# Rows of the scan and routing weights of the experts copied by DMA from DRAM instead of being spread by matmuls

### What does this kernel compute?

```python
# state space: 512 channels, 16 states each; u is the convolved, silu'd input
dt = softplus(x_ssm[..., -1:] * dt_w[:, 0] + dt_b)
def step(h, inp):
    dt_t, B_t, C_t, u_t = inp
    dA = jnp.exp(dt_t[..., None] * A)
    h = dA * h + (dt_t * u_t)[..., None] * B_t[:, None, :]
    y_t = jnp.sum(h * C_t[:, None, :], axis=-1) + D_param * u_t
    return (h, y_t)
...
# experts: c_e is the token's routing weight for this expert
h = silu(g) * u
acc = acc + h @ w_d.T * c_e[:, None]
```

### Which lines change?

The step sizes and the driven inputs are stored to DRAM, and for each group one DMA reads 8 rows of 512 values and writes each to 16 partitions. There are two such DMAs for a group, of 128 x 512 values of 4 bytes, all issued by SyncE. The step sizes land in the decay buffers, and the exponential works in place; the driven inputs land in six new SBUF buffers. The B rows stay in PSUM. The splitting of both quantities is gone from ScalarE and GpSimd. The freed PSUM bank gives the next chunk's work a bank of its own (`PRE`), and many places in the turn are moved. In the experts' layer the weights are kept as f32 in DRAM, and for each item two DMAs write a weight row of 512 tokens to the partitions of its expert, in a ring of six buffers; the matmul is gone.

```diff
-    DECAYS = 6
+    DECAYS = 8
+    DRIVEN = 6
...
+                def store_steps(k):
+                    sp.wait_ge(s_dt, k + 1)
+                    sp.dma_start(rows_of(steps_d)[:, :, k * CHUNK:(k + 1) * CHUNK], v[:]).then_inc(s_dtd, 16)
...
+                def load_rows(src, dst, K):
+                    k, s, i, j = K // GROUPS_A, K % GROUPS_A // PER_SLICE, K % PER_SLICE // 4, K % 4
+                    first = s * P + 32 * j + GROUP * i
+                    channels = src[first:first + GROUP, k * CHUNK:(k + 1) * CHUNK].rearrange("d (o t) -> d o t", o=1).broadcast_to([GROUP, N, CHUNK])
+                    return sp.dma_start(dst, channels)
+
+                def load_steps(K):
+                    if K % GROUPS_A == 0:
+                        sp.wait_ge(s_dtd, 16 * (K // GROUPS_A + 1))
+                    if K >= DECAYS:
+                        sp.wait_ge(s_scan, K - DECAYS + 1)
+                    load_rows(steps_d, decay[:, K % DECAYS, :], K).then_inc(s_dtr[K % DECAYS], 16)
+
+                def load_driven(K):
+                    if K % PER_SLICE == 0:
+                        sp.wait_ge(s_dud[K % GROUPS_A // PER_SLICE], 16 * (K // GROUPS_A + 1))
+                    if K >= DRIVEN:
+                        sp.wait_ge(s_drive, K - DRIVEN + 1)
+                    load_rows(driven_d, driven[:, K % DRIVEN, :], K).then_inc(s_ur[K % DRIVEN], 16)
...
                 def drive(K):
-                    dve.wait_ge(s_uf, K + 1)
                     c = K // GROUPS_A
+                    dve.wait_ge(s_ur[K % DRIVEN], 16 * (K // DRIVEN + 1))
...
-                    dve.tensor_tensor(banks[:, U + K % 3, :], banks[:, U + K % 3, :], b_rep[:, c % 2, :], ALU.mult).then_inc(s_drive, 1)
+                    if K >= 2:
+                        dve.wait_ge(s_scan, K - 1)
+                    dve.tensor_tensor(banks[:, DRIVE + K % 2, :], driven[:, K % DRIVEN, :], banks[:, B_ROWS + c % 2, :], ALU.mult).then_inc(s_drive, 1)
...
-                            m = pe.matmul(banks[:, DT + K_dt % 2, :], pick[rows, i, :], (dt_hi, dt_lo)[part][rows, s, :], start=part == 0, stop=part == 1)
...
-                            m = pe.matmul(banks[:, U + K_u % 3, :], pick[rows, i, :], (du_hi, du_lo)[part][rows, s, :], start=part == 0, stop=part == 1)
...
+                def load_routing(r, m):
+
+                    b, c, k3 = m // HALF, m % HALF // BLOCKS, m % BLOCKS
+                    first = k3 * P
+                    while first < (k3 + 1) * P:
+                        e = first // INTER
+                        end = min((e + 1) * INTER, (k3 + 1) * P)
+                        src = routing[bass.ds(r * (2 * PER) + b * PER + e, 1), c * CHUNK:(c + 1) * CHUNK]
+                        sp.dma_start(c_ring[first - k3 * P:end - k3 * P, m % HELD, :], src.broadcast_to([end - first, CHUNK])).then_inc(s_c[m % HELD], 16)
+                        first = end
...
-                    dve.tensor_tensor(hid[:, m % 2], gu[:, m % 2], banks[:, 4 + m % 2, :], ALU.mult).then_inc(s_hid, 1)
+                    dve.wait_ge(s_c[m % HELD], r * (32 * USES) + 32 * (m // HELD + 1))
+                    dve.tensor_tensor(hid[:, m % 2], gu[:, m % 2], c_ring[:, m % HELD, :], ALU.mult).then_inc(s_hid, 1)
...
-                    pe.matmul(banks[:, 4 + m % 2, :], row_sel[:, k3 * P:(k3 + 1) * P], c_rows[:, b, cols], start=True, stop=True).then_inc(s_uc, 1)
```

More of the change, by code:

```diff
@@ L71, in state_space_and_mlp @@
     AHEAD = 4
-    DECAYS = 6
+    DECAYS = 8
+    DRIVEN = 6
     HELD = 3
-    DT, U, Y, WORK = 0, 2, 5, 6
+    HISTORY_SLOTS = (6, 10, 13, 17)
+    TAP_SLOTS = (7, 8, 9, 11, 12, 13, 14, 15, 16, 18, 19, 20)
+    ADD_SLOTS = (8, 9, 10, 12, 13, 14, 15, 16, 17, 19, 20, 21)
+    GATE_SLOTS = (23, 24, 31, 32, 39, 40, 47, 48)
+    UP_SLOTS = (27, 28, 35, 36, 43, 44, 51, 52)
+    LIN_SLOTS = (28, 29, 36, 37, 44, 45, 52, 53)
+    DRIVE, B_ROWS, PRE, Y, WORK = 0, 2, 4, 5, 6
+    steps_d = nc.dram_tensor("step_sizes", (E, T), F32).ap()
+    driven_d = nc.dram_tensor("driven_inputs", (E, T), F32).ap()
     with ExitStack() as ctx:
@@ L146, in state_space_and_mlp @@
-        s_dtf = sem("dt_filled"); s_exp = sem("decay"); s_uf = sem("u_filled"); s_drive = sem("drive"); s_scan = sem("scan"); s_keep_h = sem("h_last"); s_gated = sem("gated")
-        s_skip = sem("skip"); s_ysum = sem("ysum"); s_yz = sem("yz"); s_op = sem("op"); s_res = sem("res"); s_st = sem("st"); s_mv = sem("mv"); s_pool = sem("pool_norm")
+        s_xp = sem("xp"); s_rows = sem("rows_hi_lo"); s_repp = sem("rep_part"); s_B = sem("B"); s_C = sem("C"); s_v = sem("v"); s_soft = sem("soft"); s_dt = sem("dt")
@@ L148, in state_space_and_mlp @@
+        s_du = sem("du"); s_dtd = sem("dt_stored"); s_dud = [sem(f"du_stored{s}") for s in range(EK)]
+        s_dtr = [sem(f"dt_rows{n}") for n in range(DECAYS)]; s_ur = [sem(f"u_rows{n}") for n in range(DRIVEN)]; s_exp = sem("decay"); s_drive = sem("drive"); s_scan = sem("scan"); s_keep_h = sem("h_last"); s_gated = sem("gated")
+        s_skip = sem("skip"); s_ysum = sem("ysum"); s_yz = sem("yz"); s_op = sem("op"); s_res = sem("res"); s_mv = sem("mv");
         s_ln = sem("ln"); s_x1 = sem("x1"); s_x1T = sem("x1T"); s_x1f = sem("x1f"); s_gp = sem("gate_part"); s_gate = sem("gate"); s_lp = sem("lin_part"); s_hid = sem("hid")
@@ L176, in _, with store_driven @@
                         sp.dma_start(dst, src).then_inc(s, 16)
+                def store_steps(k):
+                    sp.wait_ge(s_dt, k + 1)
+                    sp.dma_start(rows_of(steps_d)[:, :, k * CHUNK:(k + 1) * CHUNK], v[:]).then_inc(s_dtd, 16)
+                def store_driven(S):
+                    k, s = S // EK, S % EK
+                    sp.wait_ge(s_du, S + 1)
+                    sp.dma_start(rows_of(driven_d)[:, s, k * CHUNK:(k + 1) * CHUNK], du[:, S % 2, :]).then_inc(s_dud[s], 16)
+                def load_rows(src, dst, K):
[15 more added lines that the diff above has]
+                    load_rows(driven_d, driven[:, K % DRIVEN, :], K).then_inc(s_ur[K % DRIVEN], 16)
+                store_steps(0)
+                for s in range(EK):
+                    store_driven(s)
+                for K in range(ALL):
+                    k, at = K // GROUPS_A, K % GROUPS_A
+                    if k + 1 < CHUNKS and at == 48:
+                        store_steps(k + 1)
+                    if k + 1 < CHUNKS and at in (50, 52, 54, 56):
+                        store_driven((k + 1) * EK + (at - 50) // 2)
+                    load_steps(K)
+                    load_driven(K)
             @block.gpsimd
@@ L246, in _ @@
                         add_tap(0, e, tap)
-                step_times_u(0)
-                rest_of_dt(0)
-                rest_of_du(0)
+                for s in range(EK):
+                    step_times_u(s)
                 def turn(c):
+                    pre = c + 1 < CHUNKS
                     for u in range(64):
@@ L254, in turn @@
                             gate_pair(c * 32 + u // 2)
[L255 to L266, removed]
+                        if pre and u in (41, 43, 45, 47):
+                            step_times_u((c + 1) * EK + (u - 41) // 2)
+                        if pre and u in ADD_SLOTS:
+                            n = ADD_SLOTS.index(u)
                             add_tap(c + 1, n // 3, n % 3)
[L268 to L271, removed]
+                        if c >= 2 and u == 3:
+                            root(c - 2, 1)
+                        if c and u == 16:
                             root(c - 1, 0)
@@ L299, in normalise, with features, history @@
                     i.then_inc(s_xn, 1)
[L301 to L308, removed]
+                def features(k, d, bank=PRE):
+                    if k >= 2 and d == 0:
+                        act.wait_ge(s_zp, (k - 1) * EK)
+                    act.wait_ge(s_xnT, k * DK + d + 1)
+                    act.activation(featT[:, k % 2, d, :], banks[:, bank, :], ACT.Copy, scale=norm_w[:, d:d + 1]).then_inc(s_featT, 1)
+                def history(k, e, bank=PRE):
                     act.wait_ge(s_inp, k * EK + e + 1)
@@ L393, in layer_norm @@
                 def layer_norm(k, layer, signal):
-                    act.wait_ge(s_ln, k * 2 + layer + 1)
+                    act.wait_ge(s_ln, (k * 2 + layer + 1) * 4)
                     for j in range(CT):
@@ L418, in _ @@
                 act.wait_ge(s_in, 16 * len(in_loads))
-                features(0)
+                for d in range(DK):
+                    features(0, d, WORK + d)
                 for e in range(EK):
-                    history(0, e)
+                    history(0, e, WORK + e % 2)
                     for tap in range(TAPS - 1):
@@ L446, in turn @@
                             make_decay(K)
-                        for s in range(EK):
-                            S = c * EK + s + 1
-                            if S < EK * CHUNKS:
-                                at = (4, 20, 36, 54)[s]
-                                if u == at:
```

(173 more changed lines are left out.)

334 lines of the change are left out of this document (96 added, 238 removed).

### What did one profiled run look like?

How to read it: one execution, slowest core, us unless ns; L and a number is a source line. 1 busy time by engine, 2 the same in 40 slices (tenths; PEclk the granted TensorE clock), 3 DMA queues, 4 the chain that set the end, 5 groups by cost and what they waited for, 6 DMA issues and landing times. The chain is left out here.

```text
span 1836.3 us, 22789 instructions
## 1 busy us (share of the span) xinstructions
PE 1504.8 (82%) x8025; PEld 833.6 (45%) x8025; DVE 1053.8 (57%) x1520; ACT 812.4 (44%) x1135; POOL 611.6 (33%) x479
## 2 busy tenths in 40 slices
PE   3477787888888878977389998999917999999997
PEld 1122232234323522445343534343316888888786
DVE  3477886777677778622836272642455444444345
ACT  4556545653656344321058575767702222222221
POOL 4269566645764555402000000000004222322223
PEclk8576577989788977888799998999958999999998
DMA  4000000000000000000000000000001000000001
GB/s 154 0 1 1 0 1 1 1 1 1 1 1 0 1 1 1 1 1 19 0 2 1 2 1 4 1 2 2 2 30 63 28 28 27 27 26 1 1 0 46
DMA packets 14977, 21.86 MB, mean 12 GB/s; under 512 B 2417, under 2 KB 11505, under 8 KB 14865
## 3 DMA queue, kind: packets, MB, share of 16 engines
q1 hardware_dynamic: 14864, 20.42, 3.3%
HBM read 17.93 MB, written 2.49 MB: 11 GB/s over the span
## 5 line engine op out<-in xcount | busy, mean ns | idle before, releaser
L532 DVE TENSOR_TENSOR_SCAN h<-decay,h_last,banks 128x512 f32<-128x512 f32 x256 | 327.6, 1280 | 31.3 <-ACT decay L286 1.4
L1077 ACT ACTIVATE probs<-banks 128x1024 f32<-128x1024 f32 (+3 forms) x320 | 268.9, 894 | 151.0 <-PE banks L1398 98.9
L194 POOL TENSOR_TENSOR h<-h,c_rep 128x1024 f32<-128x1024 f32 x128 | 301.9, 2358 | 90.8 <-DVE h L532 83.2
L286 ACT ACTIVATE decay<-banks,a_rep 128x512 f32<-128x512 f32 x256 | 173.3, 687 | 316.1 <-PE banks L695 315.5
L1593 POOL TENSOR_TENSOR h_lo<-e_hid,h_hi 128x512 fp32r<-128x512 f32 x96 | 124.3, 1295 | 300.6 <-ACT h_hi L1617 300.6
L695 PE MATMUL banks<-dt_hi,pick 32*128 32x512 f32 x256 | 133.5, 588 | 88.6 <-DVE h L532 35.7
L1609 ACT ACTIVATE silu<-banks 128x512 f32<-128x512 f32 x96 | 57.4, 598 | 332.8 <-PE banks L1727 332.8
L522 DVE TENSOR_TENSOR banks<-banks,b_rep 128x512 f32<-128x512 f32 x256 | 174.2, 681 | 52.7 <-PE banks L701 52.4
L1647 DVE TENSOR_TENSOR gu<-silu,banks 128x512 f32<-128x512 f32 x96 | 66.0, 688 | 226.9 <-PE banks L1734 226.9
L1395 PE MATMUL banks<-qT,kT 128*128 128x512 bf16 (+3 forms) x640 | 167.7, 360 | 33.7 <-issue 20.1
L695 PEld LDWEIGHTS banks<-dt_hi,pick 32*128 32x128 f32 x256 | 50.1, 216 | 257.7 <-issue 156.4
(11 more groups left out here) (241 smaller groups left out, 2839.4 us busy)
## 6 DMA issues: line engine op xcount, KB each, us to landing
gu_raw<-in_gu_wT_dram SPq DMA_DIRECT2D x8, 768.0 KB, 4.5
down_raw<-in_down_wT_dram SPq DMA_DIRECT2D x8, 384.0 KB, 5.0
x_tok<-in_x_dram SPq DMA_DIRECT2D x4, 512.0 KB, 7.7
out_dram<-x_tok SPq DMA_DIRECT2D x4, 512.0 KB, 3.0
in_wT<-in_in_wT_dram SPq DMA_DIRECT2D x1, 1024.0 KB, 5.8
h<-in_w2T_dram SPq DMA_DIRECT2D x1, 1024.0 KB, 7.2
w1T<-in_w1T_dram SPq DMA_DIRECT2D x1, 1024.0 KB, 9.8
w3T<-in_w3T_dram SPq DMA_DIRECT2D x1, 1024.0 KB, 10.9
```

What stands on the lines that cost most here:

```text
L194: pool.tensor_tensor(h[:, Q % HELD, j:j + 2, :], h[:, Q % HELD, j:j + 2, :], c_rep[:, c % 2:c % 2 + 1, :].broadcast_to([P, 2, CHUNK]), ALU ...
L286: act.activation(decay[:, K % DECAYS, :], banks[:, DT + K % 2, :], ACT.Exp, scale=a_rep[:, column(K)]).then_inc(s_exp, 1)
L532: dve.tensor_tensor_scan(h[:, Q % HELD, j, :], decay[:, K % DECAYS, :], banks[:, U + K % 3, :], h_last[:, column(K)], ALU.mult, ALU.add).t ...
L1077: act.activation(probs[:, u % RING, 2 * hp:2 * hp + 2, off:], banks[:, 2 * (w % 2):2 * (w % 2) + 2, off:], ACT.Exp).then_inc(s_exp, 1)
```

### How long did it take before?

| | |
|---|---|
| median of three runs | 1841.87 us (1837.96 to 1842.31) |
| the profiled execution, and its span | 1838.45 us, 1836.3 us |
| TensorE busy, share of the span | 1504.8 us, 82% |
| VectorE busy | 1053.8 us, 57% |
| ScalarE busy | 812.4 us, 44% |
| GpSimd busy | 611.6 us, 33% |
| bytes moved by DMA | 21.86 MB |

### Did it help?

New time over old: 1.0456, so slower.

The changed kernel takes 1924.45 us (median of 4 runs, 1922.63 to 1926.88) against 1841.25 us: a ratio of 1.0456, with a 95% interval of 1.0436 to 1.0475. It is slower by 4.6%.

What follows compares the result with a forecast made beforehand. DMA loads on eight of sixteen engines were to replace TensorE as the scan's bound. 1842 + 11 (scan) + 5 (DRAM round trip) - 23 (experts) - 3 (weights' splitting) = 1832 us, range 1718 to 1875.

Steps and rivals of the forecast that it cites:

- TensorE binds the scan's stretch, and the change takes its work away: Scan: TensorE is fullest, 574 of 699 us; without its spreading matmuls VectorE alone would allow some 580 us.
- The loads run on eight of sixteen engines, and DMA takes over as the bound: Scan: source patterns beginning with eight channels use eight engines, at 173 to 205 GB/s; DMA replaces TensorE as bound.
- A group's two loads take 2.7 us, and the stretch 710 us: Scan: 524 KB per group take 2.7 us; with 20 us of stores the stretch is 710 us, 11 more than before.
- The strongest way to slower: Scan: repeated reads of the same rows hold eight engines at 3.03 us a group; whole kernel 1918 us at worst.
- The first scan comes 5 us later: Ahead of the first scan: the round trip through DRAM adds about 5 us.
- The experts save 23 us and the weights' splitting 3: Experts' layer: one matmul fewer per item saves 23 us, 5% of some 450; less splitting of weights saves 3.
- All sixteen engines, near 1720 us: Main rival: loads take 1.3 to 1.5 us a group, under VectorE; scan falls about 100 us; chance one in four.

### Why was the prediction right in its mechanism and wrong in its outcome?

The prediction was 1832 us, in a range of 1718 to 1875 us, with a small gain as the likeliest outcome. Measured were 1924.45 us, slower by 4.6%.

**The main cause.** While the scan runs, the kernel is bound by its DMA loads, at 797.6 us between the first and the last scan where the matmuls had needed 696.9. Two things hold the loads. With either alone mended the kernel is faster than the one before the change, but they are not of one size: the rows' distance only brings the scan's stretch back to what it was (697.6 us), so that the gain in the experts' layer shows, while sixteen rows shorten the stretch itself (600.9 us). First, a load's source pattern begins with 8 rows, and the loads then keep the DMA engines at half of their busy time: with every row stored twice in DRAM and 8 of the rows read, the share was 0.55 and the time 1841.5 us; with the same stores and 16 rows read, 0.91 and 1728.5 us, although these rows lay at the slower distance of 8 KB. (Each was read 8 times in place of 16. That it is the engines and not this is said by the DMA packets in work at once: about 8 with eight rows, about 16 with sixteen.) Second, the rows lie 8 KB apart: with the tables' rows 16 KB apart and nothing else changed the time fell from 1924.5 to 1822.3 us, and with tables of the same size but rows 8 KB apart it stayed at 1926.8 us.

**TensorE binds the scan's stretch, and the change takes its work away: right.** Its busy time there fell from 574 to 386 us. With sixteen rows the stretch was 600.9 us for VectorE's 522 busy us, so the room for the gain was there.

**The loads run on eight of sixteen engines, and DMA takes over as the bound: right, as far as the runs show.** No row names single engines. The share of 0.51 to 0.55 for hundreds of us, VectorE's 214 us of idle time ended by landings, and the share of 0.91 with sixteen rows all fit, and so do the packets in work at once: 7 to 10 for 92% of the time with eight rows, 15 to 18 for 69% with sixteen. The Trainium skill ("DMA: Bandwidth & Descriptors", section "Rules for kernel authors") says that an outermost dimension of size c under 16 confines a DMA to at most c engines; the runs agree.

**A group's two loads take 2.7 us, and the stretch 710 us: wrong, and this is the step that failed.** The prediction halved the 346 to 409 GB/s of the first loads to 173 to 205 GB/s and took nearly the middle, 194. The stretch came to 799 us, 89 more than forecast: 134 MB of loads in 797.6 us and the stores between them, 3.13 us a group. In 490 to 590 us, where no store was in the queue, the loads moved 173 GB/s, 3.03 us a group: the bottom of the rate's bounds. That a rate near the middle could be had is shown by the run with rows 16 KB apart: the queue held 198 GB/s, and the stretch was 697.6 us, even under the 710 of the forecast. What was missing is what the layout of the two new tables does to the reads. A typical packet took the same at both distances (the median of the 2 KB packets is 84 and 85 ns), but at 8 KB 2.6% of them took over 200 ns and held 12% of the packets' time, at 16 KB 0.3% and 1%. That is about the difference between the mean rates, 177 and 202 GB/s in the same 400 us of both kernels (250 to 650 us). The first loads of the kernel gave no warning of it; they read each byte once.

**The strongest way to slower was priced as repeated reads at 3.03 us a group, with 1918 us for the whole: this is what came** (1924.45 us), but the prediction left it outside its range. The reason given doesn't hold as it stands: in the kernel with rows 16 KB apart each row is read 16 times too, and the rate is 198 GB/s. So repetition by itself isn't what costs; whether 8 KB would cost as much without it was not run. The 3.03 us came from half of the first loads' slowest rate and not from this effect, so that the two times agree is luck.

**Fewer loads in flight than the latency needs** wasn't weighed, and it isn't the cause: with four buffers of driven rows in place of six the time rose only from 1924.5 to 1937.8 us.

**The first scan comes 5 us later: mis-sized.** It came 12 us later. The stores of the step sizes and of the products begin 8.2 us ahead of the first load, and VectorE's first wait for rows ended at 87.1 us.

**The experts save 23 us and the weights' splitting 3: right in the sum, 26.** With the experts' routing weights alone copied by DMA the kernel took 1812.8 us, 26.6 less than the kernel before, measured beside it. The up projections of the experts ran so before, and then so after (least, median, most ns; first and last start):

```profile
L1727 PE MATMUL banks<-xT_hi,gu_hi x384: 387/395/763, 1388.6 to 1817.2; 128*128 128x512 f32 x192
```

```profile
L1668 PE MATMUL banks<-xT_hi,gu_hi x384: 389/395/764, 1493.6 to 1902.7; 128*128 128x512 f32 x192
```

That is 428.6 against 409.1 us, 19.5 less for 96 matmuls where 23 were forecast. Between the last scan and the up projections 7.4 us are gained and behind them 1; how much of that is the splitting's was not measured.

**All sixteen engines, near 1720 us:** didn't happen in this change, but the price was close: 1728.45 us with sixteen rows, each stored twice.

What stays open: why 8 KB between rows is worse than 16 KB. No row shows what the long packets wait for, and no third distance was run. Sixteen rows at 16 KB weren't run either.

### What carries over to other kernels?

When a DMA spreads rows over partitions, look at the first dimension of its source: with 8 there, the DMA engines were busy for half of their time, and 16 rows there turned a loss of 4.6% into a gain of 6.1%, though twice the bytes had to be stored. Price such a load from a stretch with the same pattern (rows, their distance, their repetition), not from loads that read each byte once; where there is none, the range must reach at least to the time that the bottom of the bounds gives, which was 1918 us here and lay outside the range. And keep the distance between a scratch table's rows a free parameter: one factor of 2 in it was worth 102 us here.

### What did the runs show of the hardware that was not expected?

- Rows read together from DRAM 8 KB apart, 16 times each: 150 to 190 GB/s in most slices. The same 16 KB apart: 198 GB/s, nearly constant. The Trainium skill ("DMA: Bandwidth & Descriptors", section "Latency and other measured facts") reports rates of copies between DRAM tensors that fall from 207 to 164 and 103 GB/s as the distance of their rows (the pitch) grows from 512 KiB to 2 and 4 MiB. Here the distances are far smaller, and it was the larger of the two that was faster.
- With sixteen rows at 8 KB the engines were busy at 0.91, but a packet took 0.907 x 16 x 400 / 52,332 = 111 ns, against 82 ns on half of the engines at 16 KB. Half of its 2 KB packets took over 99 ns, and 4.8% took over 200 ns, against 2.6% in the changed kernel. More engines at work and twice the stores came together here, so which of them lengthens the packets is not shown, nor that its mean of 240 GB/s is the most that sixteen engines could do in this kernel.
- On VectorE the multiplication by the routing weights took longer once they came from SBUF. In the kernel before, and then in the kernel after (busy us, mean ns, idle before):

```profile
L1651 DVE TENSOR_TENSOR e_hid<-gu,banks 128x512 f32<-128x512 f32 x96 | 65.9, 687 | 4.3
```

```profile
L310 ACT ACTIVATE decay<-decay,a_rep 128x512 f32<-128x512 f32 x256 | 184.0, 721 | 429.7 <-DMA decay<-step_sizes 429.2
...
L1587 DVE TENSOR_TENSOR gu<-silu,banks 128x512 f32<-128x512 f32 x96 | 66.1, 688 | 188.7 <-PE banks L1668 187.7
...
L1592 DVE TENSOR_TENSOR e_hid<-gu,c_ring 128x512 f32<-128x512 f32 x96 | 83.2, 866 | 6.6 <-DVE gu L1587 2.3
```

Line 1592 took 866 ns for 128x512 with both operands in SBUF, where the same product from PSUM had taken 687 ns before, and line 1587, one operand of which is in PSUM, takes 688. Its times run from 692 to 1542 ns. The 94 during which GpSimd's subtraction for an earlier item (line 1535) was running took 870 ns in the mean, and the two without it 692; before, with one operand in PSUM, all 96 took 686 to 690 ns. So the longer times go with GpSimd at work beside them, and not with SBUF alone, as far as two cases can say; no run tests it apart. No cost of it shows in the kernel's time, since VectorE idles 188.7 us before line 1587. The decay's row shows where ScalarE's time went: 429 us of waiting for the step sizes' rows.
